# Rows of q and k laid out by lane and feature in DRAM, -max in four transfers a half, and a new table of slots

## The edit

The rows of q and k stand in DRAM by (lane, feature), then part, then pair of heads, so a load is 48 rows of one stride; for this the columns of the split weights are put in the order (feature and lane, pair), and the biases are loaded in that order. -max of a half moves in four transfers of one row each instead of two of two rows. Most stages get new slots; `LAG` stays 22, and `RUN = 2` names what was a literal 2. In SyncE's order, `qk_store` moves from -33 to -27, `rows` from -27 and -12 to -23 and -13, `x_next` from -18 to -11, `max_load` from 11 and 25 to 5 and 22, and `store` from 103 to 111 (32 slots to a batch, so `max_load` of a batch's first half now stands ahead of `qk_store` of the next batch).

```diff
@@ -38,6 +38,7 @@
 
 SLOTS = 32
 LAG = 22
+RUN = 2
 
 KEPT = 6
 
@@ -52,23 +53,23 @@
 
 AT = {
 
-    "hT": (-26,), "q": (-23,), "k": (-21,), "v": (-12,), "max_turn": (18, 32),
-    "pv": (28, 32, 36, 40, 44, 48, 52, 56), "y": (54, 59), "yT": (61,), "attn": (62,), "h2T": (67,),
-    "z": (69, 70, 73, 75), "zgT": (76,), "col": (76,), "zlT": (79,), "rbf": (79, 82, 84, 87),
-    "cos": (81, 83, 86, 88), "mix_cos": (92, 95, 97, 99), "mix_rbf": (94, 95, 97, 101),
-
-    "ln_scale": (-28,), "hT_copy": (-26,), "q_hi": (-24,), "k_hi": (-22,), "max_copy": (19, 32),
-    "pv_copy": (42, 57), "yT_copy": (60,), "ln2_scale": (65,), "h2T_hi": (67,), "z_copy": (68, 71, 73, 74),
-    "z_sums": (70, 72, 74, 75), "zgT_hi": (75,), "col_copy": (77,), "zlT_hi": (78,), "rbf_exp": (81, 84, 85, 90),
-
-    "ln_moments": (-33,), "hT_split": (-26,), "q_rest": (-24,), "k_rest": (-21,), "v_add": (-11,),
-    "max_split": (15, 30), "y_scale": (55, 58), "x1": (62,), "ln2_moments": (62,), "h2T_lo": (67,),
-    "zgT_lo": (77,), "zlT_lo": (79,), "rbf_read": (79, 82, 85, 88), "cos_read": (80, 83, 86, 91),
-    "rbf_mask": (83, 85, 89, 92), "out": (94, 96, 98, 100),
-
-    "ln_rstd": (-30,), "x_biased": (-14,), "ln2_rstd": (63,), "z_norms": (76,),
-
-    "qk_store": (-33,), "rows": (-27, -12), "x_next": (-18,), "max_load": (11, 25), "store": (103,),
+    "hT": (-25,), "q": (-23,), "k": (-21,), "v": (-12,), "max_turn": (17, 32),
+    "pv": (28, 32, 36, 40, 44, 48, 52, 56), "y": (55, 59), "yT": (60,), "attn": (62,), "h2T": (67,),
+    "z": (69, 71, 73, 74), "zgT": (76,), "col": (76,), "zlT": (79,), "rbf": (78, 82, 84, 87),
+    "cos": (80, 83, 86, 89), "mix_cos": (93, 95, 97, 99), "mix_rbf": (94, 95, 99, 101),
+
+    "ln_scale": (-28,), "hT_copy": (-25,), "q_hi": (-24,), "k_hi": (-22,), "max_copy": (17, 32),
+    "pv_copy": (42, 56), "yT_copy": (60,), "ln2_scale": (65,), "h2T_hi": (67,), "z_copy": (68, 71, 73, 74),
+    "z_sums": (71, 72, 74, 75), "zgT_hi": (75,), "col_copy": (77,), "zlT_hi": (78,), "rbf_exp": (83, 85, 86, 91),
+
+    "ln_moments": (-31,), "hT_split": (-26,), "q_rest": (-24,), "k_rest": (-21,), "v_add": (-11,),
+    "max_split": (15, 30), "y_scale": (55, 58), "x1": (63,), "ln2_moments": (63,), "h2T_lo": (67,),
+    "zgT_lo": (77,), "zlT_lo": (79,), "rbf_read": (79, 82, 85, 88), "cos_read": (80, 83, 87, 91),
+    "rbf_mask": (83, 85, 89, 92), "out": (94, 97, 98, 100),
+
+    "ln_rstd": (-31,), "x_biased": (-15,), "ln2_rstd": (63,), "z_norms": (76,),
+
+    "qk_store": (-27,), "rows": (-23, -13), "x_next": (-11,), "max_load": (5, 22), "store": (111,),
 }
 
 AT_BEFORE_LAST = {
@@ -112,7 +113,7 @@
     SETS = GROUPS * T
     SCALE = float(DH) ** -0.5
     ZC = 3 * D + 1
-    assert D == P and T == 4 and HG * 32 == P and SLOTS == H * T and ROWS + 2 <= LANE and LAG % 2 == 0
+    assert D == P and T == 4 and HG * 32 == P and SLOTS == H * T and ROWS + 2 <= LANE and LAG % 2 == 2 - RUN
 
     by_pe = [w for w in range(SLOTS) if w % HG in MASK_BY_PE]
     by_pool = [w for w in range(SLOTS) if w % HG not in MASK_BY_PE]
@@ -138,7 +139,7 @@
 
     def tiles_due(slot, lag):
 
-        return [] if slot % 2 else [hit for at in (slot, slot + 1) if (hit := tile_due(at, lag))]
+        return [] if slot % RUN else [hit for at in range(slot, slot + RUN) if (hit := tile_due(at, lag))]
 
     def score_tile(u):
 
@@ -262,8 +263,8 @@
         out_sb = sb("out_sb", [P, T, D])
 
 
-        q_dram = nc.dram_tensor("q_dram", (len(Q_PARTS), 2 * DH, H // 2, N), FP16, kind="Internal").ap()
-        k_dram = nc.dram_tensor("k_dram", (len(K_PARTS), 2 * DH, H // 2, N), FP16, kind="Internal").ap()
+        q_dram = nc.dram_tensor("q_dram", (2 * DH, len(Q_PARTS), H // 2, N), FP16, kind="Internal").ap()
+        k_dram = nc.dram_tensor("k_dram", (2 * DH, len(K_PARTS), H // 2, N), FP16, kind="Internal").ap()
 
         score_bank = [bank("score0"), bank("score1")]
         turned_bank = [bank("turned0"), bank("turned1")]
@@ -272,7 +273,8 @@
         adj_bank = [bank("adj0"), bank("adj1")]
 
 
-        s_qkv_loaded = signal("setup_qkv_loaded", 4, 16)
+        s_qkv_loaded = signal("setup_qkv_loaded", 2, 16)
+        s_bias_loaded = signal("setup_bias_loaded", 2, 16)
         s_adj_loaded = signal("setup_adj_loaded", 1, 16)
         s_loaded = signal("setup_loaded", 7, 16)
         s_blank = signal("setup_blank")
@@ -334,7 +336,7 @@
         max_lo = signal("max_lo", GROUPS)
         max_turned = signal("max_turned", GROUPS)
         max_copied = signal("max_copied", GROUPS)
-        max_loaded = [signal(f"max_loaded{h}", 2, 16) for h in range(GROUPS)]
+        max_loaded = [signal(f"max_loaded{h}", 4, 16) for h in range(GROUPS)]
         turned_filled = signal("turned_filled", SLOTS)
         probs_ready = signal("probs_ready", SLOTS)
         probs_masked = signal("probs_masked", len(by_pool))
@@ -459,11 +461,13 @@
             load_x(0)
             for dst, src in (
                 (wqkv_sb[:, :], w_qkv),
-                (bias_q[:, :], b_qkv[0:D].rearrange("(p o) -> p o", o=1)),
-                (bias_k[:, :], b_qkv[D:2 * D].rearrange("(p o) -> p o", o=1)),
                 (bqk_row[:, :], b_qkv[0:2 * D].rearrange("(o d) -> o d", o=1)),
             ):
                 sp.dma_start(dst, src).then_inc(s_qkv_loaded.sem, 16)
+            for dst, at in ((bias_q, 0), (bias_k, D)):
+
+                sp.dma_start(dst[:, :], b_qkv[at:at + D].rearrange("(h r o) -> r h o", h=H // 2, o=1),
+                             allow_slow_non_contiguous=True).then_inc(s_bias_loaded.sem, 16)
             sp.dma_start(adj_sb[:, :, :], adj.rearrange("(t p) k -> p t k", p=P)).then_inc(s_adj_loaded.sem, 16)
             for dst, src in (
                 (bias_v[:, :], b_qkv[2 * D:3 * D].partition_broadcast(P)),
@@ -489,7 +493,8 @@
                 for lane in range(2):
                     for which, place in enumerate((q_dram, k_dram)):
                         sp.dma_start(qk_rows[lane * LANE:lane * LANE + ROWS, batch % 2, which, pairs, :],
-                                     place[:, lane * DH:(lane + 1) * DH, pairs, :]
+                                     place[lane * DH:(lane + 1) * DH, :, pairs, :].rearrange(
+                                         "f c h n -> (f c) (h n)")
                                      ).then_inc(rows_loaded[half].sem, 16)
 
             for s in slots:
@@ -502,9 +507,11 @@
                         reached(sp, turned_filled, b - 2)
                     for lane in range(2):
                         row = lane * LANE + ROWS
-                        sp.dma_start(
-                            qk_rows[row:row + 2, b % 2, 0, g * HG // 2:(g + 1) * HG // 2, :],
-                            max_rows[lane * HALF:(lane + 1) * HALF, g, :]).then_inc(max_loaded[g].sem, 16)
+                        for part in range(2):
+                            place = lane * HALF + part * HALF // 2
+                            sp.dma_start(
+                                qk_rows[row + part:row + part + 1, b % 2, 0, g * HG // 2:(g + 1) * HG // 2, :],
+                                max_rows[place:place + HALF // 2, g, :]).then_inc(max_loaded[g].sem, 16)
                 if hit := due(s, "qk_store"):
                     b, _ = hit
                     reached(sp, rows_loaded[0], b - 1)
@@ -514,7 +521,7 @@
                             reached(sp, made, b, which + 1)
                             for c, p in enumerate(parts):
                                 if p == part:
-                                    sp.dma_start(places[c].rearrange("f h n -> h f n"),
+                                    sp.dma_start(places[:, c, :, :],
                                                  split[:, which, part, :]).then_inc(split_stored[which].sem, 16)
                 if hit := due(s, "rows"):
                     load_rows(*hit)
@@ -935,12 +942,16 @@
                 dve.tensor_scalar(unit[:, :].bitcast(I32), unit_root[:, :].bitcast(I32), 0x7F800000, None,
                                   ALU.bitwise_and).then_inc(s_unit.sem, 1)
                 dve.wait_ge(s_unit.sem, 1)
-                dve.tensor_scalar(wqk_parts[:, 0, :], wqkv_sb[:, 0:2 * D], unit[:, 0:1], None,
-                                  ALU.mult).then_inc(s_wqk_hi.sem, 1)
+
+                src = wqkv_sb[:, 0:2 * D].rearrange("i (w h r) -> i w r h", w=2, r=2 * DH)
+                hi, lo = [wqk_parts[:, a, :].rearrange("i (w r h) -> i w r h", w=2, r=2 * DH) for a in range(2)]
+                dve.tensor_scalar(hi, src, unit[:, 0:1], None, ALU.mult).then_inc(s_wqk_hi.sem, 1)
                 dve.wait_ge(s_wqk_hi.sem, 1)
-                dve.scalar_tensor_tensor(wqk_parts[:, 1, :], wqkv_sb[:, 0:2 * D], unit[:, 0:1],
-                                         wqk_parts[:, 0, :].bitcast(F32), ALU.mult,
-                                         ALU.subtract).then_inc(s_wqk_split.sem, 1)
+                for w in range(2):
+                    last = dve.scalar_tensor_tensor(lo[:, w, :, :], src[:, w, :, :], unit[:, 0:1],
```

(3 more changed lines are left out.)

## The program it belongs to

```python
h = relu(layernorm(x))
qkv = h @ W_qkv + b_qkv                         # 8 heads, 16 features each
scores = where(adj, einsum('bhqd,bhkd->bhqk', q, k) / sqrt(16), -inf)
x = x + einsum('bhqk,bhkd->bhqd', softmax(scores), v) @ W_out + b_out
h = relu(layernorm(x))
z_l, z_g, v = h @ Wl, h @ Wg, h @ Wv
A_l = maximum(cosine(z_l), 0), zero diagonal    # 512 x 512
A_g = exp(-squared_distance(z_g) / 2), zero diagonal
K = 0.9 * rows_to_one(A_l * adj) + 0.1 * rows_to_one(A_g * adj)
x = x + (K @ v) @ Wo
```

## The kernel as it stood

| | us |
|---|---|
| median of 3 runs | 943.88 (943.25 to 947.36) |
| profiled execution | 950.51, span 948.8 |
| TensorE busy (matmuls) | 787.5 (83%) |
| VectorE busy | 697.9 (74%) |
| GpSimd busy | 626.0 (66%) |
| ScalarE busy | 581.5 (61%) |
| mean granted clock of TensorE | 0.911 of full speed |

### Profiler output for the unedited kernel

One profiled execution on the slowest core, in us unless ns is written; L12 is line 12 of the kernel. 1 busy time (PEld: TensorE's weight loads), 2 busy tenths in 40 slices (PEclk: granted clock), 3 DMA queues, 4 the chain that ended last, 5 costly groups with the idle time before them and its releaser, 6 DMA issues.

```text
span 948.8 us, 15548 instructions
## 1 busy us (share of the span) xinstructions
PE 787.5 (83%) x4737; PEld 409.9 (43%) x4737; DVE 697.9 (74%) x1956; ACT 581.5 (61%) x1230; POOL 626.0 (66%) x707
## 2 busy tenths in 40 slices
PE   4556678888979798788979898788989878889897
PEld 2121123443535354443535354453535444454566
DVE  6345456877878787777879777777878777878366
ACT  4205558495757758484756748484765839576742
POOL 3107658586777768586777858576776848777741
PEclk9665869998999989898999989898989989999999
DMA  2120101101020201102020201102020111100000
GB/s 66 61 64 16 59 22 37 43 31 60 8 84 2 75 16 40 51 27 65 2 87 5 71 20 37 54 20 72 2 79 12 54 37 30 50 12 1 12 2 23
DMA packets 39346, 35.73 MB, mean 38 GB/s; under 512 B 2913, under 2 KB 33122, under 8 KB 39266
## 3 DMA queue, kind: packets, MB, share of 16 engines
q1 hardware_dynamic: 39266, 34.74, 11.5%
HBM read 17.70 MB, written 16.78 MB: 36 GB/s over the span
## 4 chain that ended last, share of the span: by engine, by line
PE 62%; DVE 12%; ACT 11%; issue 10%; DMA 3%; SPq 1%; POOL 1%; DVEq 0%; ACTq 0%; POOLq 0%
PE adj L749 12%; PE adj L754 12%; PE pv L740 10%; PE score L718 8%; PE work L772 6%; PE turned L726 5%; ACT probs_t L1175 4%; DVE scrap L1010 4%; PE turned L714 4%; PE work L749 2%; DVE adj_rbf L1042 2%; PE work L888 2%; DMA k_dram<-split 2%; DVE split L1084 1%; ACT split L1237 1%
## 5 line engine op out<-in xcount | busy, mean ns | idle before, releaser
L580 POOL TENSOR_TENSOR probs_t<-probs_t,keep_t 128x512 int32<-128x512 int32 x384 | 489.7, 1298 | 167.1 <-ACT probs_t L1175 165.9
L1175 ACT ACTIVATE probs_t<-turned,exp_scale 128x512 f32<-128x512 f32 x512 | 324.9, 687 | 231.5 <-PE turned L726 231.1
L1010 DVE CUSTOM_DVE_ANT_0 scrap<-score,mask_add 128x512 f32<-128x512 f32 x512 | 331.3, 684 | 105.7 <-PE score L718 105.4
L718 PE MATMUL score<-qk_rows 48*128 48x512 f16 x512 | 109.4, 423 | 74.8 <-issue 49.4
L740 PE MATMUL pv<-probs_t,v_cols 128*32 128x512 f32 x1024 | 143.6, 634 | 0.0
L726 PE MATMUL turned<-qk_rows 50*128 50x512 f16 x512 | 106.4, 410 | 0.0
L718 PEld LDWEIGHTS score<-qk_rows 48*128 48x128 f16 x512 | 25.7, 94 | 153.0 <-issue 113.5
L714 PE MATMUL turned<-bar_t,ident_b 128*128 128x512 bf16 x128 | 53.5, 418 | 30.9 <-DVE neg_max L1010 17.6
L1042 DVE SCALAR_TENSOR_TENSOR adj_rbf<-rbf_exp,mask_t 128x512 f32<-128x512 f32 x64 | 78.1, 1222 | 1.0 <-ACT rbf_exp L1209 1.0
L749 PE MATMUL adj<-zgT_parts 128*128 128x512 f32 x186 | 68.9, 484 | 1.0 <-DVE zgT_parts L1128 1.0
L754 PEld LDWEIGHTS adj<-v_cos,adj_cos 128*128 128x128 f32 x480 | 58.2, 191 | 25.0 <-issue 18.8
(11 more groups left out here) (170 smaller groups left out, 1109.9 us busy)
## 6 DMA issues: line engine op xcount, KB each, us to landing
q_dram<-split SPq DMA_DIRECT2D x48, 128.0 KB
k_dram<-split SPq DMA_DIRECT2D x48, 128.0 KB
qk_rows<-q_dram SPq DMA_DIRECT2D x64, 96.0 KB
qk_rows<-k_dram SPq DMA_DIRECT2D x64, 96.0 KB
x_sb<-in_x_dram SPq DMA_DIRECT2D x16, 256.0 KB, 5.4
out_dram<-out_sb SPq DMA_DIRECT2D x15, 256.0 KB, 6.5
qk_rows<-max_rows SPq DMA_DIRECT2D x64, 4.0 KB
adj_sb<-in_adj_dram SPq DMA_DIRECT2D x1, 256.0 KB, 3.1
```

The lines of the kernel that those rows point to most:

```text
L580: pool.tensor_tensor(tile, tile, keep_t[:, w // HG % T, :], ALU.mult).then_inc(probs_masked.sem, 1)
L718: pe.matmul(score_bank[u % 2][:, :], qk_rows[row:row + ROWS, b % 2, 0, h // 2, t * P:(t + 1) * P], qk_rows[row:row + ROWS, b % 2, 1, h // ...
L1010: dve.tensor_tensor_reduce(scrap[:, u % 2, :], score_bank[u % 2][:, :], mask_add[:, t, :], -1.0 / MAX_UNIT, 3.0e38, ALU.add, ALU.min, neg_ ...
L1175: act.activation(probs_t[:, kept(b, k), w % HG, :], turned_bank[w % 2][:, :], ACT.Exp, scale=exp_scale[:, 0:1]).then_inc(probs_ready.sem, 1)
```

## Measured

The kernel now needs 8.9% less time.

The kernel after takes 860.88 us (median; 860.13 to 862.52), the kernel before 944.49 us (median of four runs): a ratio of 0.9113 (95% interval 0.9087 to 0.914).

What follows compares the result with a forecast made beforehand. The prediction took TensorE to bound the kernel. From 943.9 us it took off 50 (36 of stalls, 14 of slow clock) and added 3 for longer waits elsewhere, giving 897 us, range 872 to 930.

Steps and rivals of the forecast that it cites:

- the small transfer of -max lands behind the row loads: Before score tiles: -max lands last, behind row loads in the same queue; TensorE starts again after 3.45 us.
- the clock falls after it: After the stall, the score matmul takes 0.61 us instead of 0.39; chain groups take near 1.6 times as long, some 2 us more.
- the rows' new layout in DRAM keeps 2 KB pieces and should matter little here: Stores and loads of q/k rows: the new DRAM layout keeps 2 KB pieces and should matter little; no time given.
- -max no longer behind the loads: SyncE's order: the wait for -max goes ahead of q/k stores and loads; -max should land near 328.5, about when wanted.
- its slower side: Slot 32: q/k rows land late, a 3 us stall each batch beside an unchanged one, about 985 us; chance of slower 0.06.
- 36 us of 49.4 us of stalls: TensorE's 14 stalls before score tiles: of 49.4 us idle, 36 us taken as removed.
- 14 us of slow clock: After the stalls: half of the 28 us from 14 spells of slow clock taken as removed, 14 us.
- less 3 us: Elsewhere in the kernel: longer waits add 3 us.
- VectorE did come closer to being the limit: VectorE becomes the limit in parts of a batch, so only half of the 28 us of slow clock is counted.

## Afterwards

### Why the prediction was wrong: right stall, wrong lever, gain too small

**Right: what the time was lost to.** The prediction said that TensorE stood for 3.5 us a batch because the small transfer of -max lands behind the row loads, and that the clock falls after it. In the trace of before, -max is issued from 218.4 to 219.8, its pieces move from 223.49 to 223.93, right after the last piece of the row loads at 223.04, and TensorE starts at 224.96 after 3.56 us of idling; its score matmul then takes 0.61 us instead of 0.39, and from 226.5 to 229.5 the granted clock is 0.50 of full speed, the lower of the two levels in the trace (1.0 and 0.5). With SyncE's five slots alone moved, so that -max is issued ahead of the loads, these stalls, which the profile puts down to no engine, fall from 49.4 us in all to 2.5 us. After the whole change a batch is 48.67 us instead of 53.97, at a clock of 1.00 instead of 0.94.

**Wrong: "the rows' new layout in DRAM keeps 2 KB pieces and should matter little here".** It is the main cause of the gain; putting this term at nothing is the step that failed. The kernel before with the new layout alone takes 864.8 us, ratio 0.9149 (0.9095 to 0.9204), against 0.9113 (0.9087 to 0.914) for the whole change. The pieces of the loads are indeed unchanged, 6144 of 2048 bytes; what changed is how much of the 16 DMA engines works at once. A store of q or k had an outermost dimension of 4 on its DRAM side and kept 0.25 of the engines busy, a load one of 3 with a share of 0.17 to 0.20; with 32 and 48 outermost, stores land 2.1 us and loads 2.7 us after issue in the kernel after, and the share reached 0.52 under stores (the layout alone) and 0.73 under loads (new loads). Two half-changes show for the stores that it is the shape and not the place: stores in the new shape into the same DRAM blocks as before land in 1.8 us (that kernel: 868.4 us), and stores in the old shape into the new blocks still leave 5.7 us between the last store and the first load (870.7 us, where only the loads are new). For the loads no run kept the place and changed the shape; what speaks for the shape there are counts. A load ended with 3 updates of its semaphore and ends with 16, a store with 4 and with 16. The count of packets fits to the unit, and all the added ones are of 4 bytes: 96 stores with 12 marks more each add 1152 (39346 to 40498), 128 loads with 13 more add 1664 (39346 to 41010). The kernel with new stores and old loads shows the loads' three engines from the side: of the 512 pieces of the output store issued behind four row loads, 416 had moved by 241.71, and the other 96, which are three sixteenths, only from 244.52 on, when the loads' pieces were nearly through (the last at 244.94), and of its 16 updates 13 had come by 242.06 and the other three only from 245.67 on. How the number of engines follows from the dimensions in general was not shown: the runs have 4, 3, 32 and 48 outermost on the DRAM side, with 4, 3, 16 and 16 marks, and for -max transfers of two rows and of one, with 2 and 8.

**Wrong: "-max no longer behind the loads" as the lever.** With SyncE's five slots alone moved as in the change, the kernel takes 1009.4 us, 6.9% slower: the stores, still on few engines, are issued 1.4 us behind the first half's -max instead of 15 us ahead of it, and the eight loads crowd behind them. TensorE then waits 37.1 us in 16 stalls for rows, which is what the prediction had named as its slower side, at 985 us. What it had not named is larger: the load of x, the next batch's input, lands 8.7 us after its issue behind those loads, VectorE waits 83.2 us for it in all, and TensorE 95.1 us for VectorE before score tiles, against 10.2 us in the kernel before. With the whole new table of slots alone it is 932.75 us, ratio 0.9862, 1.4% faster only; the unnamed stalls are down to 1.1 us there, but rows, the load of x and the output store are waited for instead (19.3, 29.7 and 31.6 us). So moving -max ahead does remove its stall, as predicted, but pays little while the loads are slow. Four transfers of -max in place of two, alone, take 952.3 us, 0.9% slower, with the 14 long unnamed stalls grown from 49.4 to 58.0 us; that this is the two further issues of about 0.7 us each, in front of the wait, was not shown apart. On top of the layout, slots and four transfers together bring at most a little: the intervals 0.9087 to 0.914 and 0.9095 to 0.9204 overlap, and these runs do not separate them.

**Why half of the new layout is nearly all of it.** Either new stores alone or new loads alone removes the stall: the unnamed waits before score tiles fall from 49.4 us to 3.2 and 3.8 us. New stores let the loads start 1.4 us after the last store instead of 5.8, so they are nearly through when -max is issued; new loads land 2.6 us after issue. The two gains do not add up (ratios 0.9207 and 0.9236, both together 0.9149, with intervals that overlap), because the stall can be removed only once.

**Mis-sized: the sum.** The prediction counted 36 us of 49.4 us of stalls, 14 us of slow clock, less 3 us, and reached 47. The slow clock was under-read from the start: the group of matmuls whose times it quotes from after and before the stall takes 1.58 us instead of 0.89, 1.8 times and not 1.6, and a batch loses 2.6 us of TensorE's time, not 2. By the traces the stalls went entirely, 49.4 us, and with them the two waits named after a DMA, 7.0 us for the first rows and 6.3 us for a -max; TensorE's busy time fell from 787.5 to 749.6 us, 37.9 us, where 14 had been counted. New waits took back the rest: 49.4 + 13.3 + 37.9 = 100.6 us against 89.0 us between the spans, which puts all of the shorter busy time down to the clock, at the same 4737 matmuls. VectorE did come closer to being the limit, 27% of the chain that ended last instead of 12%, as was said, but new waits took back only those 11.6 us. The part at the start (first score matmul at 29.42 us instead of 36.86, 7.4 us) was not in the sum at all; it is the 7.0 us wait for the first rows, which comes from the slow stores and loads too (with the new layout alone the first score matmul is at 30.2 us).

### What to carry to other kernels

For every transfer, look at the outermost dimension of both sides, not only at piece sizes: a permutation such as `h f n` with 4 outermost, or a leading dimension of 3 parts, put whole transfers on 4 or 3 of 16 DMA engines here. A DMA share that stood at 0.25 for 5.7 us while SyncE waited, and at 0.20 under loads alone, is how it looked in the windows of the profile. When a small urgent transfer lands late, first make the large ones ahead of it fast; changing the order alone cost 6.9% here, because other waits paid.

### What the runs showed of the hardware that was not expected

- A 2 KB piece of a row load took no less time with more engines at work (95 ns on average before, 110 ns with the layout alone, over the 6144 of them; median 84 ns in both); the whole transfer did, with 9.3 pieces in flight instead of 2.9. The rate grew with the marks per transfer: 73 GB/s under loads with 3, 82 GB/s under stores with 4, 200 to 202 GB/s under loads with 16 and other transfers beside them.
- A transfer with 16 marks suffered from neighbours with few: the 256 KB output store, 16 updates in every run, landed in 6.5 us before, 6.0 us with new stores but old loads, and 2.6 us with new loads. It stands right behind the loads, and with new stores and old loads three sixteenths of its pieces (96 of 512) moved only when theirs were nearly through.
- Issuing changed too: a row load takes SyncE 0.67 to 0.75 us mostly in the old form and 0.31 to 0.44 us mostly in the new one, 2.5 us less for the eight loads of a batch (93.5 and 53.7 us for all 128). A store takes 0.51 to 0.55 us (medians) before and 0.60 us after, but 0.43 us with new stores into the old blocks.
- The transfer of one row of -max ended with 8 updates of its semaphore, the one of two rows with 2. With four transfers a half the packets of the queue that SyncE's transfers use rose from 39266 to 40162, by 896 = 128 x 8 - 64 x 2 (the one other packet of the 40243 is in another queue), all of them of 4 bytes (1889 to 2785). It did not help as long as -max stood behind the loads: in the half looked at, 12 of 32 pieces still moved only after theirs.
